# Perceiver kernel: its opening and its first attention stage in one block, with the loads in pieces

**Trace summary.** The page is one execution under the profiler, slowest core; times in us unless marked ns, Lnnn a source line. Parts: engine busy times, 40 slices in busy tenths (PEclk is TensorE's granted clock), DMA queues, the critical chain, the costliest instruction groups (busy, mean ns, idle before and its releaser), DMA issues. The chain is left out here.

```text
span 1064.5 us, 26826 instructions
## 1 busy us (share of the span) xinstructions
PE 960.5 (90%) x10835; PEld 729.9 (69%) x10835; DVE 645.4 (61%) x1312; ACT 520.1 (49%) x1071; POOL 459.3 (43%) x505
## 2 busy tenths in 40 slices
PE   4899999999978788999999999988899788699994
PEld 4788888888756676888888666664366545567773
DVE  3356665656716566766778788866589657721324
ACT  2365555555436335666666566644455438242231
POOL 2123243343323244776777534313345266356343
PEclk9999999999989878999999999988999799699997
DMA  9300035000000010000000000005943010012336
GB/s 278 144 2 1 1 70 132 2 1 1 1 1 1 1 41 1 3 2 2 3 2 2 2 2 2 2 2 191 385 129 91 2 42 4 30 49 71 83 107 182
DMA packets 43369, 55.04 MB, mean 52 GB/s; under 512 B 4368, under 2 KB 34704, under 8 KB 42864
## 3 DMA queue, kind: packets, MB, share of 16 engines
q1 hardware_dynamic: 41264, 49.07, 14.7%
q0 software_dynamic: 1984, 4.26, 1.2%
HBM read 30.13 MB, written 23.19 MB: 50 GB/s over the span
## 5 line engine op out<-in xcount | busy, mean ns | idle before, releaser
L594 POOL TENSOR_TENSOR c_P<-c_P,c_rl 128x1024 f32<-128x1024 f32 x32 | 60.7, 1898 | 129.6 <-DVE c_rl L774 129.6
L1779 ACT COPY e_PT<-probsT 128x512 f32<-128x512 f32 x128 | 68.9, 591 | 81.1 <-PE probsT L1612 81.1
L671 PEld LDWEIGHTS mixed<-c_xs,c_AQ 128*128 128x128 f32 x512 | 66.4, 198 | 35.1 <-issue 33.5
L771 DVE TENSOR_REDUCE c_rl<-c_P 128x8 f32<-128x1024 f32 x32 | 39.0, 1220 | 77.0 <-ACT c_P L364 77.0
L1788 ACT ACTIVATE e_P<-e_P 128x512 f32<-128x512 f32 x128 | 74.6, 641 | 1.2 <-DVE e_P L1893 0.9
L671 PE MATMUL mixed<-c_xs,c_AQ 128*128 128x128 f32 x512 | 71.5, 286 | 2.9 <-ACT c_GT L736 1.6
L695 PE MATMUL mixed<-c_PT,c_cs 128*128 128x512 f32 x128 | 69.0, 621 | 4.9 <-ACT c_RT L745 3.1
L745 ACT COPY c_RT<-mixed 128x512 f32<-128x512 f32 x64 | 37.5, 587 | 63.2 <-PE mixed L695 63.2
L1612 PE MATMUL probsT<-W,e_P 128*128 128x128 f32 x512 | 67.5, 275 | 0.0
L705 PEld LDWEIGHTS mixed<-c_VO,c_RT 128*128 128x128 f32 x512 | 60.4, 197 | 5.3 <-ACT c_RT L745 5.3
L705 PE MATMUL mixed<-c_VO,c_RT 128*128 128x128 f32 x512 | 62.1, 281 | 2.0 <-ACT c_RT L745 2.0
(11 more groups left out here) (400 smaller groups left out, 2357.9 us busy)
## 6 DMA issues: line engine op xcount, KB each, us to landing
hbm_dist<-u_Z SPq DMA_DIRECT2D x16, 768.0 KB, 6.9
u_S<-hbm_dist SPq DMA_DIRECT2D x64, 128.0 KB, 2.7
hbm_results<-c_blank SPq DMA_DIRECT2D x1, 3072.0 KB, 15.2
e_w<-in_w SPq DMA_DIRECT2D x12, 256.0 KB, 2.8
e_dT<-hbm_results SPq DMA_DIRECT2D x12, 256.0 KB, 4.7
W<-in_wpack SPq DMA_DIRECT2D x1, 2489.0 KB, 13.0
hbm_slots<-c_blank SPq DMA_DIRECT2D x6, 350.0 KB, 6.7
e_xin<-hbm_slots SPq DMA_DIRECT2D x6, 350.0 KB, 3.7
```

The source lines that it names most:

```text
L594: pool.tensor_tensor(pr, pr, bc(rl[:, a.up, :].unsqueeze(2), [P, PAIRS, KEYS]), ALU.mult).then_inc(s["scaled"], 1)
L671: last = pe.matmul(bank[:, (h % 4) * P:(h % 4 + 1) * P], AQ[:, h, :], xs[:, a.par, :], start=True, stop=True)
L771: dve.tensor_reduce(rl[:, a.up, :], at.P[:, a.up, :].rearrange("p (g k) -> p g k", g=PAIRS), AX.X, ALU.add).then_inc(s["chain"], 1)
L1779: act.copy(PT[:, n % 2, half * 512:(half + 1) * 512], K.psT[:, half * 512:(half + 1) * 512]).then_inc(s["tcopied"], 1)
```

**Starting point.**

| | before |
|---|---|
| median of 3 runs | 1063.69 us (1063.43 to 1065.6) |
| profiled execution: span | 1064.5 us |
| mean granted TensorE clock | 0.953 |
| TensorE (PE) busy | 960.5 us, 90% |
| VectorE (DVE) / ScalarE (ACT) / GpSimd (POOL) busy | 645.4 / 520.1 / 459.3 us |
| TensorE busy, 0 to 10 us / 10 to 17 us | 0.00 / 3.11 us |
| first instruction of `front` on TensorE | at 13.89 us |
| first `gt` on TensorE | at 31.46 us |

**Reference program.**

```python
def _layernorm(x, axis=-1, eps=1e-05):
    m = jnp.mean(x, axis=axis, keepdims=True)
    v = jnp.var(x, axis=axis, keepdims=True)
    return (x - m) / jnp.sqrt(v + eps)

def _L0_xattn_ref(Q, K, V, WQ, WK, WV, WO, bO):
    D_MODEL = 128
    HEADS = 16
    DK = 64
    DV = 64
    N, ql, _ = Q.shape
    kl = K.shape[1]
    q = (Q @ WQ).reshape(N, ql, HEADS, DK)
    k = (K @ WK).reshape(N, kl, HEADS, DK)
    v = (V @ WV).reshape(N, kl, HEADS, DV)
    compat = jnp.einsum('nqhk,nlhk->nhql', q, k) / math.sqrt(DK)
    weights = jax.nn.softmax(compat, axis=3)
    attn = jnp.einsum('nhqk,nkhv->nqhv', weights, v).reshape(N, ql, HEADS * DV)
    return attn @ WO + bO

x = x + _L0_xattn_ref(_layernorm(x), ctx_1024, ctx_1024, L0_xattn_WQ, L0_xattn_WK, L0_xattn_WV, L0_xattn_WO, L0_xattn_bO)
...
```

**Change tried.** The block of `front` is gone; its parts are methods that the engines call inside the attention block. The loads come in pieces (the first four tiles of x, the identity with WQ and WK, the rest of x, a quarter of the context transposed, WV and WO, a quarter of the context, then the rest of both), each with a semaphore of its own. VectorE takes statistics and norm by groups of four tiles, by turns. A product of weights now covers a pair of row halves (two heads) alternately, into two banks, with eight matmuls in place of two times four. TensorE's order becomes: the products for `AQ`, the turn of the first group, four `gt`, the first score, then the turns of groups 1 and 2, the first product for `VO`, two `gt`, the second product for `VO` and the turn of group 3. The normalised x goes to `Xmid`, which is free in this stage.

```diff
...
+class Front:
+    def __init__(self, K, st, AQ, VO):
+        nc = K.nc
+        self.K = K
+        self.s = K.sems(st, "n1_", "stats var vareps rstd normed turned copied pre preout")
+        self.st6, self.mv, self.rstd = sb("st6", [P, TILES, 6]), sb("mv", [P, TILES, 2]), sb("rstd", [P, TILES])
+        self.xn = K.Xmid
+        self.pairs = [("WQT", "WKT", AQ, 0), ("WQT", "WKT", AQ, 1), ("WVT", "WO", VO, 0), ("WVT", "WO", VO, 1)]
+        low = [K.psT[:, 0:512], K.psT[:, 512:1024]]
+        self.psW = [low, [K.psS[1][:, 0:512], K.psS[1][:, 512:1024]], low, low]
+        self.turned = [K.psS[0][:, 0:512], K.psS[1][:, 0:512], K.psS[1][:, 512:1024], K.psS[1][:, 0:512]]
+    def loads(self, sp):
+        K, ld = self.K, self.K.load
+        x, ctxT, ctx = (K.A["x"].rearrange("t p d -> p t d"), K.A["ctxT"].rearrange("b d k -> d b k"),
+                        K.A["ctx"].rearrange("b k d -> k b d"))
+        half = P + 2 * 1024
+        sp.dma_start(K.X[:, 0:4, :], x[:, 0:4, :]).then_inc(ld["x0"], 16)
+        sp.dma_start(K.W[:, 0:half], K.A["wpack"][:, 0:half]).then_inc(ld["wq"], 16)
+        sp.dma_start(K.X[:, 4:, :], x[:, 4:, :]).then_inc(ld["x1"], 16)
+        sp.dma_start(K.ctxT[:, 0:8, :], ctxT[:, 0:8, :]).then_inc(ld["ctxT0"], 16)
+        sp.dma_start(K.W[:, half:EARLY], K.A["wpack"][:, half:EARLY]).then_inc(ld["wv"], 16)
+        sp.dma_start(K.ctx[:, 0:8, :], ctx[:, 0:8, :]).then_inc(ld["ctx0"], 16)
+        sp.dma_start(K.ctxT[:, 8:, :], ctxT[:, 8:, :]).then_inc(ld["ctxT1"], 16)
+        sp.dma_start(K.ctx[:, 8:, :], ctx[:, 8:, :]).then_inc(ld["ctx1"], 16)
+    def statistics(self, dve, g):
+        s = self.s
+        tiles = range(4 * g, 4 * g + 4)
+        for t in tiles:
+            last = dve.bn_stats(self.st6[:, t, :], self.K.X[:, t, :])
+        last.then_inc(s["stats"], 1)
+        dve.wait_ge(s["stats"], g + 1)
+        for t in tiles:
+            last = dve.bn_aggr(self.mv[:, t, :], self.st6[:, t, :])
+        last.then_inc(s["var"], 1)
+    def rows(self, dve, g):
+        dve.wait_ge(self.s["rstd"], g + 1)
+        for t in range(4 * g, 4 * g + 4):
+            last = dve.tensor_scalar(self.xn[:, t, :], self.K.X[:, t, :], self.mv[:, t, 0:1], self.rstd[:, t:t + 1],
+                                     ALU.subtract, ALU.mult)
+        last.then_inc(self.s["normed"], 1)
+    def scale(self, pool, g):
+        s, rstd, tiles = self.s, self.rstd, slice(4 * g, 4 * g + 4)
+        pool.wait_ge(s["var"], g + 1)
+        pool.tensor_scalar(rstd[:, tiles], self.mv[:, tiles, 1], LN_EPS, None, ALU.add).then_inc(s["vareps"], 1)
+        pool.wait_ge(s["vareps"], g + 1)
+        pool.tensor_tensor(rstd[:, tiles], rstd[:, tiles], self.K.nhalf[:, tiles], ALU.pow).then_inc(s["rstd"], 1)
+    def product(self, pe, i):
+        left, right, _, r = self.pairs[i]
+        if i >= 2:
+            pe.wait_ge(self.s["preout"], 2 * i)
+        for c in range(4):
+            for hh in range(2):
+                rows = slice(hh * 64, hh * 64 + 64)
+                last = pe.matmul(self.psW[i][hh][:, c * P:(c + 1) * P], self.K.w(left, (4 * r + c) * P, P)[rows, :],
+                                 self.K.w(right, (4 * r + c) * P, P)[rows, :], start=True, stop=True)
+        last.then_inc(self.s["pre"], 1)
+    def product_out(self, act, i):
+        _, _, dst, r = self.pairs[i]
+        act.wait_ge(self.s["pre"], i + 1)
+        for hh in range(2):
+            act.copy(dst[:, bass.ds(8 * r + hh, 4, 2), :],
+                     self.psW[i][hh].rearrange("p (c d) -> p c d", c=4)).then_inc(self.s["preout"], 1)
+    def turn(self, pe, g):
+        pe.wait_ge(self.s["normed"], g + 1)
+        if g == 3:
+            pe.wait_ge(self.s["copied"], 2)
+        for i in range(4):
+            last = pe.transpose(self.turned[g][:, i * P:(i + 1) * P], self.xn[:, 4 * g + i, :], self.K.ident)
+        last.then_inc(self.s["turned"], 1)
+    def turn_out(self, act, g):
+        act.wait_ge(self.s["turned"], g + 1)
+        act.copy(self.K.XnT[:, 512 * g:512 * g + 512], self.turned[g]).then_inc(self.s["copied"], 1)
...
...
         sb = lambda n, sh, dt=F32: st.enter_context(nc.sbuf_tensor("c1_" + n, sh, dt))
         AQ = sb("AQ", [P, HEADS, D])
         VO = sb("VO", [P, HEADS, D])
-        front(K, AQ, VO)
+        front = Front(K, st, AQ, VO)
         xs = sb("xs", [P, 2, P])
         GT = sb("GT", [P, 2, TB, HEADS, S])
         cs = sb("cs", [KEYS, 2, D])
...
         with nc.Block() as block:
             @block.sync
             def _(sp):
+                front.loads(sp)
                 sp.dma_start(K.R[:, :], K.A["rpack"].partition_broadcast(P)).then_inc(K.load["rows"], 16)
                 sp.dma_start(K.W[:, EARLY:], K.A["wpack"][:, EARLY:]).then_inc(K.load["rest"], 16)
                 sp.wait_ge(K.load["rest"], 16)
...
                                              bc(K.onehot[:, :].rearrange("p (i e) -> p i e", e=E0).unsqueeze(3), [P, 8, E0, HD]))
 
                 def step(a):
+                    if a.n == 4:
+                        pool.wait_ge(front.s["copied"], 4)
                     if a.u == 0:
                         tile_in(a.plus(2 * U))
+                    if a.n == 7:
+                        pool.wait_ge(K.load["ctx1"], 16)
                     context(a.plus(1))
                     scale(a.plus(1))
                     constants(a.n)
...
                             gather_heads(name, 2 * i + 1)
 
                 first = At(0, 0, U)
-                pool.wait_ge(K.load["ctx"], 16)
+                pool.memset(K.nhalf[:, :], -0.5).then_inc(K.load["const"], 1)
+                pool.wait_ge(K.load["const"], 1)
+                front.scale(pool, 0)
+                front.scale(pool, 1)
+                pool.wait_ge(front.s["copied"], 1)
                 tile_in(first)
                 tile_in(first.plus(U))
+                front.scale(pool, 2)
+                front.scale(pool, 3)
+                pool.wait_ge(K.load["ctx0"], 16)
                 context(first)
                 scale(first)
                 run_units(pool, U, TILES, step, 0)
...
                         return
                     at.scores_free(pe, a)
                     pe.wait_ge(s["gtout"], 4 * (a.t + 1))
+                    if a.n == 1:
+                        pe.wait_ge(front.s["copied"], 4)
+                    if a.n == 8:
+                        pe.wait_ge(K.load["ctxT1"], 16)
                     for c in range(PAIRS):
                         last = pe.matmul(K.psS[a.up][:, c * KEYS:(c + 1) * KEYS],
                                          GT[:, a.par, a.u, 2 * c:2 * c + 2, :].rearrange("p h q -> p (h q)"),
...
                         outputs(a.plus(-2))
                     if a.inside(TOTAL):
                         pe.wait_ge(s["scaled"], a.n + 1)
+                    if a.n == 0:
+                        pe.wait_ge(front.s["preout"], 8)
                     at.turn(pe, a)
 
                 first = At(0, 0, U)
-                for i in range(6):
-                    gt(first if i < 4 else first.plus(U), i % 4, ahead[i % 2], 2)
-                pe.wait_ge(K.load["ctxT"], 16)
+                pe.wait_ge(K.load["wq"], 16)
+                front.product(pe, 0)
+                front.product(pe, 1)
+                front.turn(pe, 0)
+                pe.wait_ge(front.s["preout"], 4)
+                for i in range(4):
+                    gt(first, i, ahead[i % 2], 2)
+                pe.wait_ge(K.load["ctxT0"], 16)
+                pe.wait_ge(front.s["copied"], 1)
                 score(first)
+                front.turn(pe, 1)
+                front.turn(pe, 2)
+                pe.wait_ge(K.load["wv"], 16)
+                front.product(pe, 2)
+                for i in range(4, 6):
+                    gt(first.plus(U), i % 4, ahead[i % 2], 2)
+                front.product(pe, 3)
+                front.turn(pe, 3)
                 run_units(pe, U, TILES, step, 2)
 
             @block.scalar
...
                     at.exp(act, a.plus(1))
 
                 first = At(0, 0, U)
-                for i in range(6):
-                    gt(first if i < 4 else first.plus(U), i % 4, ahead[i % 2])
+                front.product_out(act, 0)
+                front.product_out(act, 1)
+                front.turn_out(act, 0)
+                for i in range(4):
+                    gt(first, i, ahead[i % 2])
+                front.turn_out(act, 1)
+                front.turn_out(act, 2)
+                front.product_out(act, 2)
                 at.exp(act, first)
+                for i in range(4, 6):
+                    gt(first.plus(U), i % 4, ahead[i % 2])
+                front.product_out(act, 3)
+                front.turn_out(act, 3)
                 run_units(act, U, TILES, step, 1)
 
             @block.vector
...
                         linear_rows(dve, K, a.n - 28)
 
                 first = At(0, 0, U)
+                dve.wait_ge(K.load["x0"], 16)
+                front.statistics(dve, 0)
```

(20 more changed lines are left out.)

**Effect.** The kernel now needs 1.5% less time.

| | before | after |
|---|---|---|
| median of 4 runs each | 1064.24 us (1063.43 to 1065.6) | 1046.88 us (1045.42 to 1048.41) |
| ratio after/before, 95% interval | | 0.9845 [0.9826, 0.9865] |
| profiled execution: span | 1064.5 us | 1046.6 us |
| mean granted clock, profiled execution | 0.953 | 0.954 |
| TensorE busy | 960.5 us | 951.4 us |

The kernel is 17.4 us faster; the prediction was 1052.0 us with a range down to 1048.0. The last two lines come from the starts of the same matmul, counted from the end, in both traces, one profiled execution each (these two lie 17.9 us apart by their spans). They split the gain: 14.2 us are made in the opening, and the rest much later.

The account below looks back on a forecast made before the run. The opening was taken as bound by its order, not one engine; its summed terms put the first turn of probabilities at 36.4 us, 12 ahead of 48.5, so 1063.7 - 12 = 1051.7; predicted 1052.0 us, range 1048.0 to 1057.0.

Parts of the forecast that it names:

- the mechanism of the opening: Opening before the change: bound by its order, not one engine; TensorE idle until 13.89 us, busy 3.25 of 6 us from 42.
- the sum of the opening: From the loads to the first turn of probabilities: about 36.4 us in place of 48.5, 12 us ahead.
- The work behind the first score fills the wait for GpSimd: After the first score: VO products and three turns fill TensorE's wait; GpSimd has divided by about 32, before 36.4 us.
- The start from the loads on: Start of the opening: first two load pieces land at about 8 us, first tile ready at about 13.5 in place of 31.1.
- the terms behind the first score: TensorE after the first score: three turns 3.3 us, two products 3.1, two gt 2.7, within a sum of 22.9.
- Weight products with their row halves in alternation, at half of their time: Weight products in the opening: alternating row halves run side by side, 6.2 us in all against 12.4.
- The fallback of the prediction: Weight products in the opening: if they don't overlap, about 8 us of the gain are left.
- nearly all of it should reach the end: Behind the opening: TensorE is the busy engine, so nearly all of the 12 us reaches the end, giving 1051.7 us.
- The strongest way to the other side: Later stages: gaps return as lower clock or load waits, kernel unchanged or slower, about 1065 us; chances same 0.03, slower 0.03.

**Why the prediction missed its range.**

The direction was right, and so was the mechanism of the opening: it was bound by its order and waits, and the kernel gained all that it lost in length. The time was not in the range: 1052.0 us (1048.0 to 1057.0) was predicted, 1046.88 measured, 17.4 us gained in place of 12. Two terms failed, one in the sum of the opening (2.2 us) and one behind it, which was put at nothing (3.2 us). The first alone would have left the time in the range: 1064.2 less the 14.2 us of the opening is 1050.0. It is the second that took it out.

- **The main cause of the outcome is the shorter opening, 14.2 of 17.4 us.** The first turn of attention probabilities starts at 34.24 us in place of 48.58, and the matmuls of the first stage after it run 14.2 us earlier. The parts were undone one at a time in the changed kernel. With the old order of TensorE and ScalarE (all weight products and turns, all six `gt`, the products of the normalised input with the weights, then the first score) the lead in the first stage fell to 7.5 us, a part of 6.7, of which 1.5 came only over a stretch at half of the granted clock behind the first turn of probabilities. With the loads whole, it fell to 10.1, a part of 4.1. With all statistics ahead of all normed rows, it fell to 11.6, a part of 2.6. With the two row halves of a product one after the other it stayed at 14.0, a part of 0.2. The sum is 13.6 of 14.2. That it comes so close is not a proof that the parts add up: TensorE reached its upper level at another time in each of these kernels, and each part holds what that made; the remainder, and what the parts do together, was not isolated.
- **The work behind the first score fills the wait for GpSimd: right.** Predicted was a turn of probabilities at about 36.4 that no longer waits for the division at about 32. Measured: 34.24, and the division ended at 30.24. With the old order it came at 39.48 and waited 1.71 us for GpSimd again.
- **The start from the loads on: right where it counted.** GpSimd's copy of the first tile of normed input, from which the sum goes on, was put at 13.5 us and started at 13.61. The products were put at 8 us and came at 6.78, and that early start was worth nothing, since VectorE had to wait for the second piece of x until 9.47 us.
- **The step that failed, first: the terms behind the first score were sized at TensorE's lower level.** Behind the first score the sum took three turns of the input at 3.3 us in all, two weight products at 3.1 and two `gt` at 2.7, together 9.1 us. The first two turns took 1.0, the products 1.1 each, the `gt` 2.0 and the last turn 0.5: from the start of the first turn at 22.58 to the end of the last one at 28.37, 5.8 us for all. The rows of before that these terms came from were at the lower level for all or most of their length: an instruction of a turn or of a `gt` started every 213 ns until 36.3 us, and one of a `gt` every 111 ns after that. The new kernel reached the upper level at 18.3 us, so only what stands ahead of that was slow, and the terms were 3.3 us too much; 1.2 us came back, since the first score started 0.3 later than summed, the wait for a copy was 1.17 in place of 0.8, and the last two `gt` took 2.85 with a wait of 0.83 between them, in place of 2.3. So the turn of probabilities came 2.2 us before the forecast. The warning was in the profile: 48 instructions of `gt` took 8.19 us at 31.46 (171 ns each), while two scores of the same shape took 3.74 us for 32 (117 ns each). That the level is what slowed them is shown by the kernel before with 44 extra matmuls, whose results nobody reads, ahead of its opening: the same weight products, under the same traffic of loads, went from 3.09 to 1.71 us each.
- **Weight products with their row halves in alternation, at half of their time: wrong by itself, and the sum of it right by luck.** All four were put at 6.2 us, from rows at the lower level, and took 6.3. But two of them ran at the upper level. At one and the same level a product fell by a third, from 3.09 to 2.08 us at the lower and from 1.71 to 1.16 us at the upper: the two halves do start within 7 ns of each other, one pair every 112 ns at the upper level, but a product with one half after the other overlaps where they meet (steps of 107 ns there, 112 elsewhere), and the first step is longer in both. The row that the half was read from, 34 ns for a 64*64 matmul, is of another shape. By the Trainium skill, page "TensorEngine Tiling (Array Packing)", section "Key Properties", different tiles of the array can load weights and multiply in parallel, and the trace agrees.
- **What the alternation is worth: next to nothing in these traces.** With the halves one after the other the first turn of probabilities came only 0.2 us later. That kernel was at the upper level from 10.8 us on, with a stretch at the lower one from 14.2 to 17.6, so it was 0.9 us ahead at the first score, and the two products behind it then cost 1.1 us more. The fallback of the prediction, that about 8 us would be left if the products don't overlap, was wrong: that kernel took 1048.26 us, 15.3 less than the executions of before beside it.
- **The step that failed, second: "nearly all of it should reach the end" had no term for what the later stages add or take.** The lead of the profiled execution grew from 14.2 us at 277 us to 18.4 at the last matmul, in steps, and every step lies at or right behind a place where just one of the two kernels is at half of the granted clock: 0.8 us up to 420 us, 1.6 at 764 (a stretch of 3.4 us at half that only the kernel before has), 2.7 between 829 and 874, and 0.9 lost past 903. Between the steps it moved by less than 0.1 us. With nothing changed but the start, put off by 8.7 us, the kernel lost 11.1 by its last matmul and 12.3 by the median. And one kernel, with all statistics first, took 1054.7 us at a mean granted clock of 0.948 and 1048.5 at 0.955. So a range that reached only 4 us below the opening's sum was too narrow for a change that shifts everything behind it. The strongest way to the other side that was named, a lower clock later, had the right place but the wrong sign for this kernel: its four executions had a mean granted clock of 0.9555, against 0.9534 for 23 of before. Whether the sign was chance, and what decides where the stretches at half fall, stays open.

**What to carry to other kernels.**

Before durations are added up, look at what level TensorE ran at where they were read: two groups of one shape with different times per instruction (171 and 117 ns here) are the sign, even where the column of the clock says 1.00. Where a chain over other engines starts from a product of TensorE (here the first score), put whatever doesn't feed that chain behind it; this order was worth 5.2 us at the first turn of probabilities, and making the weight products cheaper 0.2. And read a change at the start of a long kernel first at the end of the first stage, where the distance is constant, since the later stages moved it by up to 5 us up and 2 us down, in steps. Before a few us at the end are put down to the change, compare several executions of each kernel.

**What the runs showed of the hardware that was not expected.**

- TensorE ran at its lower level for its first 11.5 us of the changed kernel (6.78 to 18.3) and for 22.6 us of the kernel before (13.89 to 36.5), although it had nearly no idle time from 14.9 to 30.2 us there. With 128-row matmuls from 1.04 us on it rose at 5.6, and with the 64-row products one half after the other at 10.8, 4.2 us after its first instruction. The kind of work does not decide it alone: with all statistics ahead of the normed rows, TensorE did the same alternating products as in the changed kernel up to 10.7 us, starting 0.1 us later, and the clock has a full entry at 11.2 us and not at 18.3. What decides it is left open.
- It can fall again within the opening: 5.65 us of idle time in the kernel before that was kept busy came with half of the granted clock from 26.1 to 32.9 us, 3.59 us of idle time in the kernel with all statistics first with half from 14.6 to 21.4, and in the kernel with the halves one after the other it was at half from 14.2 to 17.6 us after waits of 0.28 and 1.26 us only.
- The alternation of row halves starts two instructions within 7 ns and a pair every 112 ns at the upper level (213 at the lower), the step of a single one; a whole product of 16 instructions becomes a third shorter (1.16 us for 1.71), and the opening's end moved by 0.2 us.
